# A mixture-of-experts and linear-recurrence layer on eight cores: a fifth place for raw weights, and GpSimd's weight parts taken three units ahead

## The chip, the cores and the metric

The kernel runs on all 8 NeuronCores of one Trainium2 chip. Each core does 512 of the 4,096 tokens with a copy of all weights, and no core waits for another. The metric is the device time of the slowest core, in microseconds (us); lower is better. Engines: PE is TensorE's matmul, ACT ScalarE, DVE VectorE, POOL GpSimd, SP SyncE, which here issues all DMAs.

## The reference

```
xn = layernorm(x)                                  # x: 16 x 256 x 128, float32
out = x + lru(xn) + ffn(xn)
lru: h[t] = lambda * h[t-1] + B_norm xn[t]   (complex, along each sequence of 256)
     out  = real(h C) + xn * D_skip
ffn: 64 experts (hidden width 88), top 8 of the best 4 of 8 groups, weights rw, plus a shared MLP
     routed = sum_e rw[t,e] * (silu(xn Wg[e]) * (xn Wu[e])) Wd[e]
     shared = (silu(xn Sg) * (xn Su)) Sd
```

All 64 experts are computed for all tokens; the routing weight (zero for most) multiplies the up product.

## The kernel before

**Units.** The hidden rows of all experts are laid out as 44 units of 128 rows, and the shared MLP makes two more of 88: 46 units (`U`), numbered 0 to 45. For each unit PE computes a gate product and an up product (`gate_and_up`), ACT applies silu to the gate in PSUM (`silu`, L577), DVE multiplies the up by the token's routing weight (`up`, L720) and then with the gate (`product`, L735), and PE adds the unit's down product to `p_y` (`down`). Four units make a group (`GU`), so there are groups 0 to 10; the first unit of group g is 2 + 4g. Group 4 is units 18 to 21, group 5 is 22 to 25.

**Slots.** Every engine runs the same loop over u, written out by hand. I call what an engine does for loop index u its slot u. PE's slot u holds gate and up of unit u and then the down of an earlier unit: `DOWN_TRAIL` puts it 4 units behind for u of 11 to 14 and 5 behind for u of 15 to 39.

**Split and full.** The data is float32. A product in "three passes" (L914 to L916) uses float32r parts: hi weight by hi data, lo weight by hi data, hi weight by lo data. For a weight block ("gate 4" is the gate block of group 4, 128 x 512) ACT casts the hi part (`block_hi`, L554) and POOL subtracts for the lo part (`block_lo`, L446). All gate and up products are done so. The down product of a group is either "split", with parts of the down block and of the hidden unit (`hi`, L588 on ACT, and lo on POOL, L479, or for even units from 16 on DVE, L829), or "full": one float32 matmul (L950, two records in the trace) with the raw weights. `FULL_GROUPS` names the full ones. The down block of group 4 has a slot in `SLOT_OF` (15), so its parts are made, though group 4 is full and nothing reads them.

**What sets the order.** `SLOT_OF` gives the slot in which ACT and POOL convert each block. ACT does in slot u silu(u), hi of a unit two or three behind (`HI_TRAIL`), and then the slot's block. POOL does lo(u), which waits for ACT's hi(u), and then the slot's block; so POOL comes to the block of slot u after ACT's slot u + 2. The recurrence's steps stand between, at the slots of three tables (`between` on POOL, `recurrence` on ACT and DVE).

**Rings.** Raw weights come in one DMA for each group from group 1 on (768 KB) into `raw_w`, of four places. SP waits until a place is free: until the lo parts of the old group are made and, for a full group, its last down is done (L383 to L388). The parts `w_hi` and `w_lo` have four places each of gate, up and down.

Of the kernel before, what the change touches and what calls it, by code (L numbers as in the profile page):

```python
# [18 lines left out]
F32R = mybir.dt.float32r  # L19
# [5 lines left out]
P = 128  # L25
# [30 lines left out]
def build(nc, x_tok, x_feat, small, shared_down, lru_mats, routed, out):  # L56
# [5 lines left out]
    GROUPS, _, KINDS, GU, _ = routed.shape  # L62
# [5 lines left out]
    W = GU * P  # L68
# [8 lines left out]

    HI_TRAIL = ((16, 3), (U, 2))
    DOWN_TRAIL = ((7, 7), (10, 6), (11, 5), (15, 4), (40, 5), (U, 4))
    FULL_GROUPS = (0, 1, 4, 6, 8, GROUPS - 1)  # L80
    W_RING = 4
    RAW_RING = 4
    HALF_T = T // 2
    assert D == P and R * E == P and SUB * E <= 512

# [1 line left out]
    with ctx:  # L87
        def sb(name, shape, dt=F32):
            return ctx.enter_context(nc.sbuf_tensor(name, shape, dt))
# [39 lines left out]
        raw_lru = sb("raw_lru", [P, 4, P])  # L129
        lru_w = [sb(f"lru_w_{h}", [P, 4, P], F32R) for h in ("hi", "lo")]  # L130
        raw_w = sb("raw_w", [P, RAW_RING, KINDS, W])
        w_parts = [sb(f"w_{h}", [P, W_RING, KINDS, W], F32R) for h in ("hi", "lo")]

        up_w = sb("up_w", [P, UP_RING, T])
        hid = sb("hid", [P, RING, T])
# [22 lines left out]
        def part(k):  # L158
# [79 lines left out]
        def block_part(b, h):  # L238

            i, kind = divmod(b, KINDS)  # L240
            return w_parts[h][:, i % W_RING, kind, :]

        def raw_block(b):
            i, kind = divmod(b, KINDS)
            return raw_w[:, i % RAW_RING, kind, :]

        def unit_weights(u, kind):

            if u >= SC:
                i, c = divmod(u - SC, GU)  # L250
                return [w[:, i % W_RING, kind, c * P:(c + 1) * P] for w in w_parts]
            return [w[:, kind, u * SH:(u + 1) * SH] for w in shared]

        def full_down(u):
# [12 lines left out]

        FULL = [u for u in range(U) if u < SC or (u - SC) // GU in FULL_GROUPS]
        SPLIT = [u for u in range(U) if u not in FULL]
        HEAD_BLOCKS = [0, 1, 3, 4, 6, 7]  # L270
        SLOT_OF = {9: 7, 10: 8, 8: 9, 11: 10, 12: 12, 13: 13, 14: 15} | {
            b: (b // KINDS - 1) * GU + b % KINDS + (b // KINDS == GROUPS - 2)
            for b in range(5 * KINDS, BLOCKS) if b % KINDS < 2 or b // KINDS not in FULL_GROUPS}
        LATER_BLOCKS = sorted(SLOT_OF, key=SLOT_OF.get)
# [94 lines left out]
        def _(sp):  # L369
# [29 lines left out]
        def _(pool):  # L399
# [132 lines left out]
            def state_lo_im():  # L532
                state_lo(1)

            between = {9: gamma, 15: clamp, 18: re_cos, 20: im_sin, 22: im_cos, 23: re_sin,
                       29: out_re_cos, 31: out_im_sin, 33: out_re_sin, 35: out_im_cos, 37: state_lo_re,
                       40: state_lo_im}
            for u in range(EARLY, U - GU):
                if u in POOL_LO:
                    lo(u)  # L540
                for b in slot_blocks(u):
                    block_lo(b)
                if u in between:
                    between[u]()

        @block.scalar
        def _(act):
# [93 lines left out]
            def state_hi_im():  # L641
                state_hi(1)

            recurrence = {6: weight_out, 11: angle, 13: turns, 14: whole_turns, 23: decay_table, 18: sine, 19: cosine,
                          20: drive_tables, 38: state_hi_re, 41: state_hi_im}
            DRIVE_OUT_SLOTS = [11, 13]

            def lru_hi():
# [21 lines left out]
        def _(dve):  # L670
# [162 lines left out]
            angle, turns, less = (angles[:, k, :] for k in range(3))  # L833
# [23 lines left out]
            def carry():  # L857
# [2 lines left out]
                                         ALU.mult, ALU.add).then_inc(carried_ready, 1)  # L860

            recurrence = {15: [(turned, "less_a")], 16: [(turned, "less_b")],
                          24: [(rotated, "in_re")], 26: [(rotated, "in_im")],
                          27: [(scan, 0, 0), (scan, 0, 1)], 28: [(scan, 1, 0)], 29: [(scan, 1, 1)],
                          35: [(rotated, "h_re")], 39: [(rotated, "h_im")], 41: [(carry,)]}
            for u in range(EARLY, U):
                up(u)
                for f, *k in recurrence.get(u, []):
# [214 lines left out]
```

## Time and profile before

| what | value |
|---|---|
| time, median of 3 runs (lowest to highest) | 119.87 us (119.69 to 120.03) |
| the profiled execution's own time, and its span on core 2, the slowest | 119.88 us, 118.1 us |
| spans of the 8 cores | 116.7 to 118.1 us |
| busy: PE, DVE, POOL, ACT | 112.4, 86.9, 81.3, 63.6 us |
| granted TensorE clock | 1.0 on seven cores, 0.999 on core 0 |

The time holds some 1.8 us around the span. A busy PE is not one at its peak: its record of a matmul runs into the next one's, so the pace is read from start to start. In a timeline row stand the start, the duration, engine, line, operation, output<-inputs, and in brackets an idle time before it with what ended it.

### The profile page before, as it was taken

Reading aid. Unit: us, or ns where it says so; the run is one execution under the profiler, and the core shown is the slowest. Engines: PE = TensorE matmul, PEld = TensorE weight load, DVE = VectorE, ACT = ScalarE, POOL = GpSimd, SP = SyncE. Lnnn points to the kernel's source line nnn. Section 1 sums busy time; section 2 is a strip of 40 time slices with the busy share of each in tenths; the row PEclk is TensorE's granted clock in tenths of the full one; section 3 lists DMA queues with packets and bytes.
Section 4 is the critical chain, followed back from the end, with each engine's and each line's share of the span. In section 5 each row is a group of like instructions: output and inputs, shape, how many; then the busy total and the mean of one; then the engine's idle time right before and its main releaser. Section 6 shows DMA issues by size and latency. Waiting matters only on the chain.

```text
span 118.1 us, 1499 instructions; the slowest of 8 cores (116.7 to 118.1 us)
## 1 busy us (share of the span) xinstructions
PE 112.4 (95%) x444; PEld 79.3 (67%) x444; DVE 86.9 (74%) x170; ACT 63.6 (54%) x120; POOL 81.3 (69%) x81
## 2 busy tenths in 40 slices
PE   6999999999999999599999999999999899999990
PEld 2357688566577678388777587876688575788770
DVE  0676994899624679665776899999899579898522
ACT  4038998474153989609837741726763613752100
POOL 4256999999700789997999879870849996553000
PEclk9999999999999999999999999999999999999999
DMA  2999980000250089700000019400034000000002
GB/s 86 124 311 287 330 308 4 0 0 6 29 237 0 0 283 233 289 0 6 0 0 0 0 31 329 176 0 0 6 96 171 0 0 0 0 0 0 0 0 89
DMA packets 2842, 10.12 MB, mean 86 GB/s; under 512 B 315, under 2 KB 1043, under 8 KB 2835
## 3 DMA queue, kind: packets, MB, share of 16 engines
q1 hardware_dynamic: 2835, 10.04, 27.5%
q8 instruction: 3, 0.05, 0.2%
q14 instruction: 4, 0.03, 0.1%
HBM read 9.78 MB, written 0.26 MB: 85 GB/s over the span
## 4 chain that ended last, share of the span: by engine, by line
PE 78%; POOL 11%; issue 4%; DMA 3%; DVE 1%; ACT 1%; SPq 0%; POOLq 0%; DVEq 0%
PE p_y L950 17%; PE p_u L914 8%; PE p_u L916 8%; PE p_u L915 7%; PE p_g L916 6%; PE p_g L915 6%; PE p_g L914 6%; POOL w_lo L446 5%; POOL hid_lo L479 4%; PE p_y L914 3%; PE p_y L916 3%; DMA x_in<-x_tok 3%; PE p_y L915 3%; PE p_s L914 2%; PE p_s L916 2%
## 5 line engine op out<-in xcount | busy, mean ns | idle before, releaser
L446 POOL TENSOR_TENSOR w_lo<-raw_w,w_hi 128x512 fp32r<-128x512 f32 x28 | 37.3, 1349 | 1.7 <-ACT w_hi L554 1.7
L720 DVE TENSOR_TENSOR up_w<-p_u,weight_T 128x512 f32<-128x512 f32 x41 | 28.0, 684 | 14.2 <-PE p_u L916 12.2
L577 ACT ACTIVATE p_g<-p_g 128x512 f32<-128x512 f32 x34 | 19.9, 585 | 22.6 <-PE p_g L916 22.6
L479 POOL TENSOR_TENSOR hid_lo<-hid,hid_hi 128x512 fp32r<-128x512 f32 x13 | 17.1, 1318 | 18.4 <-ACT hid_hi L588 18.4
L950 PE MATMUL p_y<-hid,raw_w 128*128 128x512 f32 x44 | 22.1, 592 | 0.0
L554 ACT CAST w_hi<-raw_w 128x512 fp32r<-128x512 f32 x28 | 17.4, 620 | 5.7 <-DMA raw_w<-routed 5.7
L914 PE MATMUL p_g<-x_hi,w_hi 128*128 128x512 f32 x37 | 20.3, 548 | 0.0
L914 PE MATMUL p_u<-x_hi,w_hi 128*128 128x512 f32 x44 | 17.9, 407 | 1.7 <-POOL w_lo L446 1.7
L735 DVE TENSOR_TENSOR hid<-p_g,up_w 128x512 f32<-128x512 f32 x26 | 17.9, 688 | 1.3 <-DVE up_w L720 0.5
L916 PE MATMUL p_u<-x_lo,w_hi 128*128 128x512 f32 x44 | 17.4, 396 | 0.0
L915 PE MATMUL p_u<-x_hi,w_lo 128*128 128x512 f32 x44 | 17.3, 394 | 0.0
L916 PE MATMUL p_g<-x_lo,w_hi 128*128 128x512 f32 x37 | 14.6, 394 | 0.0
L915 PE MATMUL p_g<-x_hi,w_lo 128*128 128x512 f32 x37 | 14.5, 392 | 0.0
L914 PEld LDWEIGHTS p_u<-x_hi,w_hi 128*128 128x128 f32 x44 | 8.3, 188 | 5.0 <-POOL w_lo L446 3.4
L914 PEld LDWEIGHTS p_g<-x_hi,w_hi 128*128 128x128 f32 x37 | 7.0, 188 | 4.9 <-issue 2.4
L950 PEld LDWEIGHTS p_y<-hid,raw_w 128*128 128x128 f32 x44 | 8.2, 188 | 2.7 <-issue 1.0
L915 PEld LDWEIGHTS p_g<-x_hi,w_lo 128*128 128x128 f32 x37 | 7.0, 189 | 4.3 <-issue 3.4
L916 PEld LDWEIGHTS p_u<-x_lo,w_hi 128*128 128x128 f32 x44 | 8.2, 187 | 2.0
L915 PEld LDWEIGHTS p_u<-x_hi,w_lo 128*128 128x128 f32 x44 | 8.3, 188 | 1.7
L916 PEld LDWEIGHTS p_g<-x_lo,w_hi 128*128 128x128 f32 x37 | 6.9, 187 | 1.6
L914 PE MATMUL p_y<-hid_hi,w_hi 128*128 128x512 f32 x20 | 8.0, 400 | 0.0
L916 PE MATMUL p_y<-hid_lo,w_hi 128*128 128x512 f32 x20 | 7.9, 393 | 0.0
(168 smaller groups left out, 178.6 us busy)
## 6 DMA issues: line engine op xcount, KB each, us to landing
raw_w<-routed SPq DMA_DIRECT2D x10, 768.0 KB, 8.1
raw_w<-routed SPq DMA_DIRECT2D x1, 512.0 KB, 7.1
x_in<-x_tok SPq DMA_DIRECT2D x2, 128.0 KB, 3.2
raw_w<-routed SPq DMA_DIRECT2D x1, 256.0 KB, 8.7
raw_lru<-lru_mats SPq DMA_DIRECT2D x1, 256.0 KB, 8.8
x_res<-x_feat SPq DMA_DIRECT2D x1, 256.0 KB, 12.9
y_feat<-early_up SPq DMA_DIRECT2D x2, 128.0 KB, 1.8
small_in<-small SPq DMA_DIRECT2D x1, 242.0 KB, 5.4
```

The lines of the kernel that those rows point to most:

```text
L446: pool.tensor_tensor(block_part(b, 1), raw_block(b), block_part(b, 0).bitcast(F32), ALU.subtract).then_inc(w_lo_ready, 1)
L479: pool.tensor_tensor(hid_parts[1][:, u % RING, :], hid[:, u % RING, :], hid_parts[0][:, u % RING, :].bitcast(F32), ALU.subtract).then_inc( ...
L554: act.copy(block_part(b, 0), raw_block(b)).then_inc(w_hi_ready, 1)
L577: act.activation(early_silus[u][0:rows(u), :] if u < EARLY else gate, gate, ACT.Silu).then_inc(silu_ready, 1)
L720: dve.tensor_tensor(up_w[:, u % UP_RING, :], banks[UP_BANK[u]][:, :], weight_T[:, :], ALU.mult).then_inc(up_ready, 1)
L735: dve.tensor_tensor(hid_place(u), banks[GATE_BANK[u]][:, :], up_w[:, u % UP_RING, :], ALU.mult).then_inc(hid_ready, 1)
L914: pe.matmul(out_, w_hi, m_hi, start=start, stop=False)
L915: pe.matmul(out_, w_lo, m_hi, start=False, stop=False)
L916: return pe.matmul(out_, w_hi, m_lo, start=False, stop=stop)
L950: pe.matmul(p_y[:, :], full_down(u), hid_place(u), start=first, stop=last).then_inc(y_done, 1)
```

## The change

1. `RAW_RING` goes from 4 places to 5, so groups 0 to 4 load without a wait, and the load of group g waits for group g - 5.
2. Group 4 leaves `FULL_GROUPS`: its four downs become split, and hi and lo parts of hidden units 18 to 21 are made.
3. The down parts get rings of their own (`down_parts`, three places, counted over the split groups 2, 3, 4, 5, 7, 9), and `w_parts` holds gate and up alone. The hi part of down 5 now waits for the down of unit 13, where before it waited for unit 9.
4. The blocks of group 4 move from slots 12, 13, 15 to 11, 12, 13.
5. POOL takes the block of slot u + 3 in its slot u (`POOL_AHEAD`); slot 9 takes slots 9 to 12 at once, ahead of the small `gamma` steps.
6. The recurrence's steps from ACT's sine on move one to three slots later on the three engines.

```diff
-    FULL_GROUPS = (0, 1, 4, 6, 8, GROUPS - 1)
+    FULL_GROUPS = (0, 1, 6, 8, GROUPS - 1)
+    SPLIT_GROUPS = [i for i in range(GROUPS) if i not in FULL_GROUPS]
+    DOWN_RING = 3
+    POOL_AHEAD = 3
     W_RING = 4
-    RAW_RING = 4
+    RAW_RING = 5
...
         def block_part(b, h):
             i, kind = divmod(b, KINDS)
+            if kind == 2:
+                return down_parts[h][:, SPLIT_GROUPS.index(i) % DOWN_RING, :]
             return w_parts[h][:, i % W_RING, kind, :]
...
-        SLOT_OF = {9: 7, 10: 8, 8: 9, 11: 10, 12: 12, 13: 13, 14: 15} | {
+        SLOT_OF = {9: 7, 10: 8, 8: 9, 11: 10, 12: 11, 13: 12, 14: 13} | {
...
-            if i >= W_RING:
-                eng.wait_ge(u_ready if kind < 2 else y_done, last_unit(i - W_RING) + 1)
+            if kind < 2 and i >= W_RING:
+                eng.wait_ge(u_ready, last_unit(i - W_RING) + 1)
+            if kind == 2 and SPLIT_GROUPS.index(i) >= DOWN_RING:
+                eng.wait_ge(y_done, last_unit(SPLIT_GROUPS[SPLIT_GROUPS.index(i) - DOWN_RING]) + 1)
...
-            between = {9: gamma, 15: clamp, 18: re_cos, 20: im_sin, 22: im_cos, 23: re_sin,
+            between = {9: gamma, 15: clamp, 20: re_cos, 21: im_sin, 22: im_cos, 24: re_sin,
...
-                for b in slot_blocks(u):
-                    block_lo(b)
+                if u < 2 * GU + 1:
+                    slots = [u]
+                elif u == 2 * GU + 1:
+                    slots = range(u, u + POOL_AHEAD + 1)
+                else:
+                    slots = [u + POOL_AHEAD]
+                for slot in slots:
+                    for b in slot_blocks(slot):
+                        block_lo(b)
```

Later on the three engines: DVE's rotation sums of the input from slots 24, 26 to 27, 29, its scans from 27 to 29 to 30 to 32, its output sums from 35, 39 to 37, 40; ACT's sine, cosine and tables from 18, 19, 20 to 20, 21, 22.

**POOL, the stretch of slots 7 to 15, before.** `w_lo` is a block's lo part, `hid_lo` a hidden unit's, `cols` the gamma steps, `angles` the clamp of the recurrence's angle.

```order
L439 TENSOR_SCALAR cols<-cols 128x1 [waits rates_step]
L441 TENSOR_TENSOR cols<-cols 128x1 [waits rates_step]
L479 TENSOR_TENSOR hid_lo<-hid,hid_hi 128x512 [waits hi_ready]
L446 TENSOR_TENSOR w_lo<-raw_w,w_hi 128x512 [waits w_hi_ready]
L479 TENSOR_TENSOR hid_lo<-hid,hid_hi 128x512 [waits hi_ready] x2
L446 TENSOR_TENSOR w_lo<-raw_w,w_hi 128x512 [waits u_ready,w_hi_ready]
L479 TENSOR_TENSOR hid_lo<-hid,hid_hi 128x512 [waits hi_ready]
L446 TENSOR_TENSOR w_lo<-raw_w,w_hi 128x512 [waits u_ready,w_hi_ready]
L479 TENSOR_TENSOR hid_lo<-hid,hid_hi 128x512 [waits hi_ready] x2
L446 TENSOR_TENSOR w_lo<-raw_w,w_hi 128x512 [waits y_done,w_hi_ready]
L485 TENSOR_SCALAR angles<-angles 128x256 [waits angle_step]
L446 TENSOR_TENSOR w_lo<-raw_w,w_hi 128x512 [waits u_ready,w_hi_ready]
```

**The same stretch in the changed kernel** (`down_lo` is a down block's lo part).

```order
L454 TENSOR_TENSOR w_lo<-raw_w,w_hi 128x512 [waits u_ready,w_hi_ready] x2
L445 TENSOR_SCALAR cols<-cols 128x1 [waits rates_step]
L447 TENSOR_SCALAR cols<-cols 128x1 [waits rates_step]
L449 TENSOR_TENSOR cols<-cols 128x1 [waits rates_step]
L487 TENSOR_TENSOR hid_lo<-hid,hid_hi 128x512 [waits hi_ready]
L454 TENSOR_TENSOR down_lo<-raw_w,down_hi 128x512 [waits w_hi_ready]
L487 TENSOR_TENSOR hid_lo<-hid,hid_hi 128x512 [waits hi_ready] x3
L454 TENSOR_TENSOR w_lo<-raw_w,w_hi 128x512 [waits u_ready,w_hi_ready]
L487 TENSOR_TENSOR hid_lo<-hid,hid_hi 128x512 [waits hi_ready]
L454 TENSOR_TENSOR w_lo<-raw_w,w_hi 128x512 [waits u_ready,w_hi_ready]
L487 TENSOR_TENSOR hid_lo<-hid,hid_hi 128x512 [waits hi_ready]
L454 TENSOR_TENSOR down_lo<-raw_w,down_hi 128x512 [waits y_done,w_hi_ready]
```

Gate 4 and up 4 (the first two rows with u_ready) stood behind the hid_lo of units 12 and 13; now they are ahead of all hidden parts. Gate 5 and up 5 stood behind hid_lo of unit 15 and later; now they are behind those of 13 and 14, and down 5 is ahead of the clamp.

**ACT, slots 18 to 21, before** (`p_s` is the gate bank of units 19 and 23; `nsin_t` the sine).

```order
L577 ACTIVATE p_g<-p_g 128x512 [waits g_ready]
L588 CAST hid_hi<-p_g 128x512 [waits y_done,hid_ready]
L554 CAST w_hi<-raw_w 128x512 [waits y_done,raw_loaded5]
L593 ACTIVATE nsin_t<-angles 128x256 [waits angle_step]
L594 ACTIVATE angles<-angles 128x256
L577 ACTIVATE p_s<-p_s 128x512 [waits g_ready]
L588 CAST hid_hi<-hid 128x512 [waits y_done,hid_ready]
```

**The same in the changed kernel.**

```order
L592 ACTIVATE p_g<-p_g 128x512 [waits g_ready]
L603 CAST hid_hi<-p_g 128x512 [waits y_done,hid_ready]
L569 CAST down_hi<-raw_w 128x512 [waits y_done,raw_loaded5]
L592 ACTIVATE p_s<-p_s 128x512 [waits g_ready]
L603 CAST hid_hi<-hid 128x512 [waits y_done,hid_ready]
L592 ACTIVATE p_g<-p_g 128x512 [waits g_ready]
L603 CAST hid_hi<-p_g 128x512 [waits y_done,hid_ready]
L569 CAST w_hi<-raw_w 128x512 [waits u_ready,raw_loaded6]
L608 ACTIVATE nsin_t<-angles 128x256 [waits angle_step]
L609 ACTIVATE angles<-angles 128x256
```

The sine, which waits for POOL's clamp, stood ahead of silu 19. Now it is behind silus 19 and 20, the casts of hidden units 17 and 18 (the latter one of the four new ones) and the cast of gate 6.

**POOL, slots 20 to 23, in the changed kernel**: `lru` are the four rotations of the recurrence's input, rows of `w_lo` are gate 7 and up 7, and the second `hid_lo` is of unit 23.

```order
L501 TENSOR_TENSOR lru<-lru,gcos_t 128x512 [waits tables_ready,drive_moved]
L487 TENSOR_TENSOR hid_lo<-hid,hid_hi 128x512 [waits hi_ready]
L454 TENSOR_TENSOR w_lo<-raw_w,w_hi 128x512 [waits u_ready,w_hi_ready]
L501 TENSOR_TENSOR lru<-lru,gnsin_t 128x512 [waits rotate_step]
L454 TENSOR_TENSOR w_lo<-raw_w,w_hi 128x512 [waits u_ready,w_hi_ready]
L501 TENSOR_TENSOR lru<-lru,gcos_t 128x512 [waits rotate_step]
L487 TENSOR_TENSOR hid_lo<-hid,hid_hi 128x512 [waits hi_ready]
```

Each weight part here is taken three slots before its old place, with the hidden unit of a later slot behind it.

## Rows read from the trace of the kernel before

**Rows 1.** The page, part 1: busy time and share of the span.
```profile
PE 112.4 (95%) x444; PEld 79.3 (67%) x444; DVE 86.9 (74%) x170; ACT 63.6 (54%) x120; POOL 81.3 (69%) x81
```
**Rows 2.** PE's waits: us in total, times, longest.
```profile
PE p_u L914 <- POOL w_lo L446: 1.7, 2, 1.2
```
**Rows 3.** Timeline, all engines, 46.8 to 50.2 us: around up 18.
```profile
46.02 1.56 POOL L479 TENSOR_TENSOR hid_lo<-hid,hid_hi 128x512 fp32r<-128x512 f32 x1
...
46.82 0.39 PE L914 MATMUL p_g<-x_hi,w_hi 128*128 128x512 f32 x1
...
47.28 0.40 PE L916 MATMUL p_g<-x_lo,w_hi 128*128 128x512 f32 x1
47.55 1.26 POOL L446 TENSOR_TENSOR w_lo<-raw_w,w_hi 128x512 fp32r<-128x512 f32 x1
...
48.86 0.50 PE L914 MATMUL p_u<-x_hi,w_hi 128*128 128x512 f32 x1 [1.18 <-POOL w_lo L446]
```
**Rows 4.** PE's timeline from 56 and from 91 us: gates of 22, 23, 38, 39.
```profile
56.61 0.39 PE L914 MATMUL p_g<-x_hi,w_hi 128*128 128x512 f32 x1
...
58.91 0.40 PE L914 MATMUL p_s<-x_hi,w_hi 128*128 128x512 f32 x1
...
91.50 0.39 PE L914 MATMUL p_g<-x_hi,w_hi 128*128 128x512 f32 x1
...
94.35 0.40 PE L914 MATMUL p_s<-x_hi,w_hi 128*128 128x512 f32 x1
```
**Rows 5.** PE's timeline, 50 to 70 us: gate 19, downs 14, 15, 18, 22.
```profile
50.35 0.40 PE L914 MATMUL p_s<-x_hi,w_hi 128*128 128x512 f32 x1
...
51.74 0.40 PE L914 MATMUL p_y<-hid_hi,w_hi 128*128 128x512 f32 x1
...
53.83 0.40 PE L914 MATMUL p_y<-hid_hi,w_hi 128*128 128x512 f32 x1
...
60.31 1.02 PE L950 MATMUL p_y<-hid,raw_w 128*128 128x512 f32 x2
...
69.30 0.40 PE L914 MATMUL p_y<-hid_hi,w_hi 128*128 128x512 f32 x1
```
**Rows 6.** POOL's timeline, 87 to 96 us: lo(33) and gate 9.
```profile
87.31 1.29 POOL L479 TENSOR_TENSOR hid_lo<-hid,hid_hi 128x512 fp32r<-128x512 f32 x1 [1.96 <-ACT hid_hi L588]
88.56 1.75 POOL L446 TENSOR_TENSOR w_lo<-raw_w,w_hi 128x512 fp32r<-128x512 f32 x1
```
**Rows 7.** ACT's timeline, 46 to 55 us: silu 18, down 5's cast, sine.
```profile
47.72 0.58 ACT L577 ACTIVATE p_g<-p_g 128x512 f32<-128x512 f32 x1 [0.32 <-PE p_g L916]
...
48.69 0.63 ACT L554 CAST w_hi<-raw_w 128x512 fp32r<-128x512 f32 x1
52.97 0.42 ACT L593 ACTIVATE nsin_t<-angles 128x256 f32<-128x256 f32 x1 [3.65 <-POOL angles L485]
```
**Rows 8.** POOL's timeline from 27 us: three weight parts in a row.
```profile
27.06 3.78 POOL L446 TENSOR_TENSOR w_lo<-raw_w,w_hi 128x512 fp32r<-128x512 f32 x3
```
**Rows 9.** Groups by line: DVE's lo parts; busy us, mean ns, idle before.
```profile
L829 DVE TENSOR_TENSOR hid_lo<-p_g,hid_hi 128x512 fp32r<-128x512 f32 x7 | 4.8, 685 | 2.4 <-ACT hid_hi L588 2.4
```
**Rows 10.** SP's timeline, 38 to 42 us: the loads of groups 5, 6 and 7.
```profile
39.39 2.54 SPq L389 DMA_DIRECT2D raw_w<-routed  x3
```
**Rows 11.** The page, part 6: the longest transfer, KB, median us to landing.
```profile
x_res<-x_feat SPq DMA_DIRECT2D x1, 256.0 KB, 12.9
```
**Rows 12.** PE's timeline from 110 us: the start of `join`.
```profile
110.76 0.68 PE L914 MATMUL p_s<-state_hi,lru_w_hi 128*128 128x256 f32 x1
```
**Rows 13.** DVE's timeline, 68 to 92 us: rotation sums and scans.
```profile
68.87 0.95 DVE L846 TENSOR_TENSOR lru<-lru 128x512 f32<-128x512 f32 x1
...
74.57 0.68 DVE L854 TENSOR_TENSOR_SCAN lru<-decay,lru 128x256 f32<-128x256 f32 x1
...
76.34 1.79 DVE L854 TENSOR_TENSOR_SCAN lru<-decay,lru 128x256 f32<-128x256 f32 x1
...
87.54 1.62 DVE L846 TENSOR_TENSOR lru<-lru 128x512 f32<-128x512 f32 x1
```

More of the change, by code:

```diff
@@ L131, in build @@
         raw_w = sb("raw_w", [P, RAW_RING, KINDS, W])
-        w_parts = [sb(f"w_{h}", [P, W_RING, KINDS, W], F32R) for h in ("hi", "lo")]
+        w_parts = [sb(f"w_{h}", [P, W_RING, 2, W], F32R) for h in ("hi", "lo")]
+        down_parts = [sb(f"down_{h}", [P, DOWN_RING, W], F32R) for h in ("hi", "lo")]
         up_w = sb("up_w", [P, UP_RING, T])
@@ L250, in unit_weights @@
                 i, c = divmod(u - SC, GU)
-                return [w[:, i % W_RING, kind, c * P:(c + 1) * P] for w in w_parts]
+                return [block_part(i * KINDS + kind, h)[:, c * P:(c + 1) * P] for h in range(2)]
             return [w[:, kind, u * SH:(u + 1) * SH] for w in shared]
@@ L533, in state_lo_im @@
                 state_lo(1)
-            between = {9: gamma, 15: clamp, 18: re_cos, 20: im_sin, 22: im_cos, 23: re_sin,
-                       29: out_re_cos, 31: out_im_sin, 33: out_re_sin, 35: out_im_cos, 37: state_lo_re,
-                       40: state_lo_im}
+            between = {9: gamma, 15: clamp, 20: re_cos, 21: im_sin, 22: im_cos, 24: re_sin,
+                       31: out_re_cos, 33: out_im_sin, 34: out_re_sin, 36: out_im_cos, 38: state_lo_re,
+                       41: state_lo_im}
             for u in range(EARLY, U - GU):
@@ L642, in state_hi_im @@
                 state_hi(1)
-            recurrence = {6: weight_out, 11: angle, 13: turns, 14: whole_turns, 23: decay_table, 18: sine, 19: cosine,
-                          20: drive_tables, 38: state_hi_re, 41: state_hi_im}
+            recurrence = {6: weight_out, 11: angle, 13: turns, 14: whole_turns, 23: decay_table, 20: sine, 21: cosine,
+                          22: drive_tables, 39: state_hi_re, 42: state_hi_im}
             DRIVE_OUT_SLOTS = [11, 13]
@@ L862, in _ @@
             recurrence = {15: [(turned, "less_a")], 16: [(turned, "less_b")],
-                          24: [(rotated, "in_re")], 26: [(rotated, "in_im")],
-                          27: [(scan, 0, 0), (scan, 0, 1)], 28: [(scan, 1, 0)], 29: [(scan, 1, 1)],
-                          35: [(rotated, "h_re")], 39: [(rotated, "h_im")], 41: [(carry,)]}
+                          27: [(rotated, "in_re")], 29: [(rotated, "in_im")],
+                          30: [(scan, 0, 0), (scan, 0, 1)], 31: [(scan, 1, 0)], 32: [(scan, 1, 1)],
+                          37: [(rotated, "h_re")], 40: [(rotated, "h_im")], 42: [(carry,)]}
             for u in range(EARLY, U):
```

## The prediction

> **What bounds the kernel now.** I read the busy shares first. PE is busy for 95% of the span [rows 1], the others for 74% or less. So the question is in which places PE does not run at its own pace. The waits name one releaser in the body of the kernel: up products that wait for a weight block's lo part on POOL, 1.7 us in two waits [rows 2]. The timeline shows the first. Gate 18's last pass starts at 47.28; up 18 starts only at 48.86, just after POOL has made the lo part of up 4, begun at 47.55, right behind a hidden unit's lo part begun at 46.02 [rows 3]. Nothing was missing for that part: its cast was long done, and it stood in POOL's queue behind lo(13).
>
> I price the waits from gate start to gate start, since one wait also delays the pass behind it. A unit with a split down takes 53.83 - 51.74 = 2.09 us when nothing waits [rows 5]. Units 18, 22 and 38 take 50.35 - 46.82 = 3.53, 58.91 - 56.61 = 2.30 and 94.35 - 91.50 = 2.85 us [rows 3 to 5]. Above 2.09 that is 1.44 + 0.21 + 0.76 = **2.41 us**. The middle one is too small for the table of waits, but it is also an up product on POOL's part (up 5). I looked at PE's starts one by one from 21 us to the end, and these are the only three places.
>
> The third wait shows the pattern best. POOL sat idle for 1.96 us until lo(33) could be made at 87.31, while gate 9 stood behind it, and came at 88.56 with no wait for its cast [rows 6]; a rotation and then up 9 followed.
>
> **The change, part by part.** Times below are on the clock of the profiled execution. Up to gate 18, at 46.82, PE has nothing to gain or lose; after it the changed kernel's PE should go on at 2.09 a unit: gate of unit 18 + n at 46.82 + 2.09n, to unit 31.
>
> *POOL takes blocks three slots ahead, and group 4 early.* This removes the waits, if POOL gets there. Three parts in a row take 3.78 us, 1.26 each from start to start [rows 8]. Gate 4 and up 4 are cast in slots 11 and 12, six units ahead of up 18, and POOL has nothing else then. With these two gone from between them, lo(13) is made by about 46, where it began before [rows 3], and gate 5, lo(14) and up 5 follow: ready at 47.2 and 49.8, wanted at 55.2 and 55.9. Group 9's blocks are cast in slots 33 and 34 and wanted in slot 38: some 9 us later, with at most five instructions (6.3 us) before them on POOL. All three waits go: **-2.41**.
>
> The price is that a hidden unit's lo part now stands behind a block of a later slot. The tightest place that I find is lo(23). Gate 24 starts at 46.82 + 6 x 2.09 = 59.36 and ends some 0.86 later, as gate 18 does (its last pass at 47.28 lasts 0.40 [rows 3]). ACT starts silu there and gets to the third instruction 0.97 us after silu's start, which then lasts 0.63 [rows 7]: gate 7 is cast at 60.26 + 0.97 + 0.63 = 61.9. POOL waits for it, and then has gate 7, a rotation, up 7, a rotation and lo(23): 5 x 1.26 = 6.3, so lo(23) is ready at 68.2. PE wants it for down 23 in slot 28: 46.82 + 10 x 2.09 + 1.40 (gate and up) = 69.1. Slack 0.9 us. For lo(25), three instructions on, it is 72.0 against 73.3. I price it at nothing; bounds: nothing, or, if all five instructions took the longest time seen for a part, 1.75 instead of 1.26 [rows 3, 6, 8], 5 x 0.49 = 2.45, less the slack: +1.5. I take nothing, since rows 8 are the nearest (parts in a row, nothing of the recurrence on DVE beside them): DVE's first rotation sum is in slot 27, near the end of this chain.
>
> *Group 4 split.* Four full downs become three passes. From down 18 to down 22, four units take 69.30 - 60.31 = 8.99, 2.25 each [rows 5], against 2.09. PE gains 4 x 0.16 = **0.63 us**. The hidden parts have to be made for that: four casts on ACT, two lo parts on POOL (2 x 1.26) and two on DVE (2 x 0.69 [rows 9]). The block's parts cost nothing more, since down 4's were made already. DVE's slots 19 and 21 hold up, product and a lo part, three instructions of about 0.7, just 2.1. ACT's fullest slot is 20: silu, cast 18, cast of gate 6, sine and its partner, about 2.3 against 2.09; slot 21 makes it good. Hidden unit 18 is cast as ACT's second instruction of slot 20, which gate 20 opens at 51.86: cast by 53.0, lo part by 53.8 [rows 7, 9]; gate 22, which takes its bank over, starts at 55.2. If these covers failed, PE would wait for the excess alone, a few tenths.
>
> *Raw ring of five.* Group 4 arrives earlier, and groups 8 to 10 no longer wait for downs far behind. PE's waits name no transfer, so this gains nothing by itself; it lets gate 4 be cast in slot 11. Group 6's load now goes out where group 5's did, at 39.4 [rows 10], and those of groups 7, 8 and 9 right behind it. It is first cast in ACT's slot 20, near 52.9: 13.5 us later, more than the longest transfer of the trace, 12.9 [rows 11]. Nothing.
>
> *Down ring of three.* Down 5's cast, at 48.69 now [rows 7], must wait for down 13, which ends at 46.82 + 1.40 + 0.86 = 49.1. ACT stands for 0.4 us; silu 19 is queued behind it but its gate ends only at 49.8. POOL takes the block at 51.0. Nothing.
>
> *The recurrence's steps.* The sine stalls ACT for 3.65 us, with silu 19 behind it [rows 7]. In its new slot the clamp (POOL near 52.6) is ahead of it (ACT near 53.5). PE did not wait for that stall, so no gain. DVE's output sum in slot 37 has to wait for POOL's rotation until about 91.2, some 1.8 us, but up 37 is out by then, and product 37, behind it, is wanted only five slots on. The last state part now stands behind lo(41), which follows gate 43 (at 101.0) by silu, cast and lo part; with its own 1.3 to 1.75 it is made near 106, and the join, at 110.76 [rows 12] less 3.0, wants it at 107.7. Nothing, with 1.7 us to spare.
>
> **Sum**: 119.88 - 2.41 - 0.63 = **116.84 us** against the profiled execution's own time, which is 0.01 above the median of 119.87. The tail, behind the last product, is as before.
>
> **Rivals.**
>
> *A. POOL is late for lo(23) or lo(25).* For: the slack of 0.9 rests on a chain of ten instructions. Against: one long instruction among the five costs 0.49 at most and leaves slack. Between nothing and +1.5: the time is 117.2 to 118.3, say **117.8**. Chance 0.15.
>
> *B, the other side: DVE becomes the bound in slots 27 to 32.* There it does two rotation sums and four scans beside its 13 other instructions. Alone a sum takes 0.95 and a scan 0.68; beside a POOL instruction 1.62 and 1.79 [rows 13]. Unhindered, the second sum ends near 74, and two ups, two products, three scans and lo(30) (8 x 0.66) bring DVE to 79.3; gate 34 wants lo(30) at 80.3. If all six collide, DVE is later by 2 x 0.67 + 4 x 1.11 = 5.8 us, against that 1.0 in hand. PE then waits 4.8: 116.84 + 4.8 = **121.6**. It comes out slower than before once more than 1.0 + 3.0 + 0.4 = 4.4 of the 5.8 are spent, that is with five of the six hit. Against: by the sums above POOL has nothing to do between 74.5 and 81, where the scans fall. By the Trainium skill (SBUF — State Buffer, "SBUF: two separate sides") the port pair that the two engines share is "an exclusive lock, not a bandwidth split", so a DVE instruction with two SBUF inputs fully blocks against one of GpSimd's. By that rule each hit costs up to a whole POOL instruction, and the trace agrees: 1.79 against 0.68. Chance 0.06: two thirds of it slower, the rest near no change, at 119.6 or so.
>
> *C. Part of the change does not act.* Should ACT, not POOL's order, be what makes group 9's parts late (rows 6 show no wait for the cast of gate 9, so I doubt it), the third wait would stay: **117.6**. Chance 0.05.
>
> **How the numbers follow.** Forecast 0.74, A 0.15, B 0.06, C 0.05. The likeliest time is 116.84. Below, the range takes in the scatter of the runs, 0.2 to either side, and a little for a head that starts earlier: 116.5. Above, it reaches through C and most of A: 118.0. Left out are a little of the forecast, the end of A, and B. A difference within 0.3% (0.36 us) is about what a measurement of this kernel cannot tell from none. Faster needs under 119.5: all but B and a little, 0.93; same 0.03; slower 0.04.
>
> **What would show it.** In the changed profile: no PE wait for `w_lo` in the body; gate to gate 2.09 for units 18 to 30 throughout, with no L950 matmul between downs 10 and 25; POOL's long idle time ahead of hid_lo of unit 10 filled by gate 4 and up 4; no ACT wait at the sine nor for raw_w; `join` near 107.7. I am wrong if PE shows a wait for hid_lo near 69 or 73 (A), or for a bank that DVE frees near 80, with scans of 1.7 (B), or if the span falls by under 2.5 us with no wait to see.

## The result, and the profile after

The changed kernel takes 116.81 us (median of 4 runs, 116.50 to 117.19) against 119.85 for the kernel before on the same chip: ratio 0.9747, interval 0.9715 to 0.978. The forecast was 116.84. That it was met to 0.03 us is luck, since the four runs lie up to 0.7 us apart. The profiled execution took 116.74, with a span of 114.9. Executions in which one die ran over 1% longer at a lower granted clock are left out of the ratios, here and below.

Most comparisons below use one stretch that repeats to within 0.1 us from core to core. I call it **the body**: from the start of gate 18 to the start of the last downs (the line behind `last_downs`). Before, it lasts 66.63 us (46.82 to 113.45), after 63.56 (46.78 to 110.34), on the other cores up to 63.66. The 3.0 to 3.1 us between them are the 2.41 + 0.63 of the forecast. The head, up to gate 18, is the same to 0.04 us on the slowest core of each; over the cores it lasts 45.4 to 46.8 us before and 45.8 to 46.8 after.

The page's parts 1 and 4 of the changed kernel: busy time, and who holds the chain that ended last.

```profile
PE 110.3 (96%) x448; PEld 80.3 (70%) x448; DVE 85.4 (74%) x172; ACT 66.2 (58%) x124; POOL 82.8 (72%) x83
...
PE 91%; DMA 3%; DVE 2%; POOL 1%; SPq 0%; issue 0%; DVEq 0%
```

PE is busy for 96% where it was for 95% [rows 1], though the span is shorter by 3 us. Part 4 says it more sharply: the same line before read `PE 78%; POOL 11%; issue 4%`. POOL has all but left the chain. All waits of PE that the changed kernel's table lists:

```profile
PE p_y L909 <- DVE zeros L686: 1.2, 1, 1.2
PE p_u L921 <- DVE x_norm L719: 0.7, 1, 0.7
```

Both are in the head. The waits of [rows 2] are gone, and with them the third. PE's timeline of the changed kernel (start, length, line, tile), at the places of [rows 3]:

```profile
46.78 0.39 PE L929 MATMUL p_g<-x_hi,w_hi 128*128 128x512 f32 x1
...
47.47 0.40 PE L929 MATMUL p_u<-x_hi,w_hi 128*128 128x512 f32 x1
...
48.87 0.39 PE L929 MATMUL p_s<-x_hi,w_hi 128*128 128x512 f32 x1
...
69.04 0.40 PE L929 MATMUL p_y<-hid_hi,down_hi 128*128 128x512 f32 x1
...
107.65 0.68 PE L929 MATMUL p_s<-state_hi,lru_w_hi 128*128 128x256 f32 x1
```

Up 18 starts right behind gate 18 instead of 1.2 us later, and gate 19 follows gate 18 by 2.09. So do the other gates up to unit 31, each behind its forerunner. Down 23 is at 69.04 (forecast 69.1), the join at 107.65 (107.7).

### The profile page after: what moved, and what is told of

Its sections match the earlier page's. It is cut to its first block, busy times and chain, and to the rows that moved or that the text cites. A ratio compares the mean times of both kernels' runs of the same rounds, so it can differ in the third digit from the quotient of the medians.

```text
span 114.9 us, 1518 instructions; the slowest of 8 cores (114.2 to 114.9 us)
## 1 busy us (share of the span) xinstructions
PE 110.3 (96%) x448; PEld 80.3 (70%) x448; DVE 85.4 (74%) x172; ACT 66.2 (58%) x124; POOL 82.8 (72%) x83
## 4 chain that ended last, share of the span: by engine, by line
PE 91%; DMA 3%; DVE 2%; POOL 1%; SPq 0%; issue 0%; DVEq 0%
PE p_y L965 15%; PE p_u L931 9%; PE p_u L929 9%; PE p_u L930 9%; PE p_g L931 8%; PE p_g L929 8%; PE p_g L930 8%; PE p_y L929 5%; PE p_y L931 5%; PE p_y L930 5%; DMA x_in<-x_tok 3%; PE p_s L929 2%; PE p_s L931 2%; PE p_s L930 2%; POOL rstd L424 1%; DVE x_norm L719 1%
## 5 line engine op out<-in xcount | busy, mean ns | idle before, releaser
L454 POOL TENSOR_TENSOR w_lo<-raw_w,w_hi 128x512 fp32r<-128x512 f32 x22 | 29.1, 1326 | 12.4 <-ACT w_hi L569 12.4
L487 POOL TENSOR_TENSOR hid_lo<-hid,hid_hi 128x512 fp32r<-128x512 f32 x15 | 19.5, 1300 | 6.3 <-ACT hid_hi L603 6.2
L929 PE MATMUL p_g<-x_hi,w_hi 128*128 128x512 f32 x37 | 19.1, 516 | 0.0
L965 PE MATMUL p_y<-hid,raw_w 128*128 128x512 f32 x36 | 18.0, 592 | 0.0
L750 DVE TENSOR_TENSOR hid<-p_g,up_w 128x512 f32<-128x512 f32 x24 | 16.5, 689 | 0.7
L569 ACT CAST w_hi<-raw_w 128x512 fp32r<-128x512 f32 x22 | 13.7, 624 | 0.0
L844 DVE TENSOR_TENSOR hid_lo<-p_g,hid_hi 128x512 fp32r<-128x512 f32 x9 | 6.2, 688 | 5.0 <-ACT hid_hi L603 4.9
L929 PE MATMUL p_y<-hid_hi,down_hi 128*128 128x512 f32 x24 | 9.6, 401 | 0.0
L931 PE MATMUL p_y<-hid_lo,down_hi 128*128 128x512 f32 x24 | 9.4, 393 | 0.0
L930 PE MATMUL p_y<-hid_hi,down_lo 128*128 128x512 f32 x24 | 9.3, 387 | 0.0
```

The costliest lines, as they stand in the source:

```text
L487: pool.tensor_tensor(hid_parts[1][:, u % RING, :], hid[:, u % RING, :], hid_parts[0][:, u % RING, :].bitcast(F32), ALU.subtract).then_inc( ...
L569: act.copy(block_part(b, 0), raw_block(b)).then_inc(w_hi_ready, 1)
L750: dve.tensor_tensor(hid_place(u), banks[GATE_BANK[u]][:, :], up_w[:, u % UP_RING, :], ALU.mult).then_inc(hid_ready, 1)
L844: dve.tensor_tensor(hid_parts[1][:, u % RING, :], hid_place(u), hid_parts[0][:, u % RING, :].bitcast(F32), ALU.subtract).then_inc(lo_dve, 1)
L929: pe.matmul(out_, w_hi, m_hi, start=start, stop=False)
L930: pe.matmul(out_, w_lo, m_hi, start=False, stop=False)
```

## What stood near the edge

POOL's timeline of the changed kernel, at the new places of the weight parts (in brackets the idle time before, and who ended it):

```profile
34.45 1.28 POOL L454 TENSOR_TENSOR w_lo<-raw_w,w_hi 128x512 fp32r<-128x512 f32 x1 [2.36 <-ACT w_hi L569]
36.00 1.29 POOL L454 TENSOR_TENSOR w_lo<-raw_w,w_hi 128x512 fp32r<-128x512 f32 x1 [0.27 <-ACT w_hi L569]
...
61.87 1.29 POOL L454 TENSOR_TENSOR w_lo<-raw_w,w_hi 128x512 fp32r<-128x512 f32 x1 [1.13 <-ACT w_hi L569]
...
66.88 1.30 POOL L487 TENSOR_TENSOR hid_lo<-hid,hid_hi 128x512 fp32r<-128x512 f32 x1
68.13 1.74 POOL L454 TENSOR_TENSOR down_lo<-raw_w,down_hi 128x512 fp32r<-128x512 f32 x1
```

Gate 4 and up 4 are made at 34 to 37.3, some ten us before they are wanted. The chain to lo(23) begins at 61.87 (forecast 61.9) and ends at 66.88 + 1.30 = 68.18 (68.2): slack 0.86. The part right behind it took 1.74, hit by DVE's sum; lo(23) just escaped. For lo(25) that hit counts: it ends at 72.39 where the forecast had 72.0, and down 25 starts at 73.22, so its slack is 0.83 and not 1.3. There are two tight places, not one.

ACT in the changed kernel, against the stalls of [rows 7]:

```profile
49.12 0.62 ACT L569 CAST down_hi<-raw_w 128x512 fp32r<-128x512 f32 x1 [0.36 <-PE p_y L931]
...
53.33 0.43 ACT L608 ACTIVATE nsin_t<-angles 128x256 f32<-128x256 f32 x1
```

The cast of down 5 waits 0.36 us for down 13 (forecast 0.4, at 49.1). The sine does not wait at all.

DVE in the changed kernel, at rival B's place: the first rotation sum, three of the four scans, lo(30), and later the first output sum.

```profile
68.01 0.71 DVE L861 TENSOR_TENSOR lru<-lru 128x512 f32<-128x512 f32 x1
...
74.12 2.35 DVE L869 TENSOR_TENSOR_SCAN lru<-decay,lru 128x256 f32<-128x256 f32 x2
...
77.58 0.67 DVE L869 TENSOR_TENSOR_SCAN lru<-decay,lru 128x256 f32<-128x256 f32 x1
...
78.76 0.67 DVE L844 TENSOR_TENSOR hid_lo<-p_g,hid_hi 128x512 fp32r<-128x512 f32 x1
...
91.08 1.76 DVE L861 TENSOR_TENSOR lru<-lru 128x512 f32<-128x512 f32 x1 [1.63 <-POOL lru L501]
```

One scan was hit (1.77; the pair's 2.35 is 1.77 and a plain one, overlapping), against the six hits that B counted. lo(30) ends at 79.43 (forecast 79.3), gate 34 starts at 80.25. That this margin came out is in part luck, for two errors cancel: the forecast had the second rotation sum end near 74 and no POOL work beside the scans, but the sum ended at 72.94, 1.1 earlier, and the first scan met POOL's last weight part (until 75.34) and lost 1.1. Otherwise the forecast's picture holds in the changed kernel. What the time of two kernels cannot tell is which parts of the change earned it, and whether the covers that I priced at nothing do any work.

## The experiments

The first four (group 4 full, no look-ahead, a ring of four, old slots) ran while the chip granted a clock of 0.81 in stretches, so their times are longer by some 2 us, the kernel before among them (121.78). On cores 4 to 7 the stretch lies before the body, from about 15 to 30 us. On cores 0 to 3 it ends near 24 us, and in most of these profiles it comes back for 6 to 10 us between 44 and 56 us, largely inside the body. It does so in the kernel with group 4 full too, where PE waits for nothing. So for these four I compare ratios, and bodies on cores 4 to 7. Two rows of the kernel with group 4 full, the same window on core 0 and on core 4 (the last three numbers are PE's granted clock, the DMA share and GB/s):

```profile
46.00:54.00 8.00, 8.00 (x33) 6.57 (x33) 6.32 (x11) 5.47 (x11) 8.00 (x8) 0.86 0.23 78
46.00:54.00 8.00, 8.00 (x36) 6.45 (x35) 7.41 (x12) 6.17 (x13) 7.91 (x7) 1.00 0.59 190
```

**The changed kernel again**, in the second series.

> The changed kernel itself once more, since the chip of the first four experiments granted a lower clock in one stretch. Ratio to the kernel before 0.975 (0.972 to 0.978), and from gate 18's start to the start of the last downs 63.56 us, as in the first profile, against 66.63 before.

Measured: 117.2 us, ratio 0.975 (0.9721 to 0.978), body 63.56 to 63.66. The body can be trusted to 0.1 us.

### Taking one part out of the changed kernel

**Group 4 full again.**

```diff
-    FULL_GROUPS = (0, 1, 6, 8, GROUPS - 1)
-    SPLIT_GROUPS = [i for i in range(GROUPS) if i not in FULL_GROUPS]
+    FULL_GROUPS = (0, 1, 4, 6, 8, GROUPS - 1)
+    SPLIT_GROUPS = [i for i in range(GROUPS) if i not in FULL_GROUPS or i == 4]
```

> The changed kernel with group 4 full again (its down parts are still made, as in the kernel before; everything else as changed). My theory, that a split down saves PE 0.155 us and its extra hidden parts are covered: 116.8 + 0.6 = 117.4 us, downs 18 to 21 as single float32 matmuls, four units at 2.25 us, no wait of PE anywhere. Rival, that the hidden parts of units 18 to 21 cost elsewhere what PE gains: 116.8, no difference.

Measured: ratio 0.9826 (0.9801 to 0.9852); body 64.21 to 64.25 on cores 4 to 7, longer by 0.6, and no new wait. From gate 23 to gate 28, where PE's slots hold the four downs, it takes 11.08 instead of 10.44. On cores 0 to 3 the body is 64.8, by the lower clock shown above. The term 4 x 0.16 = 0.63 is confirmed by itself.

**No look-ahead on POOL.**

```diff
-    POOL_AHEAD = 3
+    POOL_AHEAD = 0
```

> The changed kernel with POOL_AHEAD = 0: POOL takes a block in its own slot again, all other parts of the change stay. If the look-ahead carries the whole 2.4 us of removed waits: 119.2 us, with waits of 1 us and more for up 4 and up 9 as before. My own count of POOL's queue says that most of the first wait is gone by group 4's earlier slots alone, and leaves waits of a few tenths at down 14, up 5, up 7 and up 9: 117.1 us (116.9 to 117.9).

Measured: 119.89 and 120.35 us in the two executions that can be compared, 0.984 to 0.988 of the kernel before (without an interval); body 64.94 to 64.97 on cores 4 to 7: longer by 1.3 to 1.4. From gate to gate, units 19, 33 and 38 take 2.56, 2.59 and 2.59 instead of 2.09 to 2.25. PE's waits without look-ahead:

```profile
PE p_y L929 <- POOL hid_lo L487: 0.2, 1, 0.2
PE p_u L929 <- POOL w_lo L454: 0.2, 1, 0.2
```

My +0.3 was too little, the rival's +2.4 too much. The other parts of the change, without any look-ahead, remove about half of what the three waits cost. That it is the earlier slots of group 4's blocks among them is not shown by itself.

**A ring of four.**

```diff
-    RAW_RING = 5
+    RAW_RING = 4
```

> The changed kernel with RAW_RING = 4. My theory, that no transfer was on PE's path: 116.8 us (to 117.0), though ACT waits again for raw_w, about 1.5 us at gate 4 (landing near 35.4) and about 1.8 us at gate 10 (loaded only after down 29, near 83, landing near 88). Rival, that the fifth place is what lets POOL run ahead: a wait of PE near up 18 or up 42, 117.5 us or more.

Measured: ratio 0.9806 (0.9783 to 0.9829), and yet the body is 63.56 to 63.66 on six cores, unchanged (the other two, 64.3, have the low clock in it). The loss lies before it: on the slowest core gate 14 to gate 15 takes 3.33 instead of 2.48. On the others it takes 2.63 to 3.55, by when the load lands. With the ring of four, ACT waits for the load of group 4:

```profile
ACT w_hi L569 <- DMA raw_w<-routed: 3.2, 3, 1.5
```

POOL's and PE's timeline of the same kernel:

```profile
38.15 2.72 POOL L454 TENSOR_TENSOR w_lo<-raw_w,w_hi 128x512 fp32r<-128x512 f32 x2 [5.46 <-ACT w_hi L569]
...
41.98 1.28 POOL L487 TENSOR_TENSOR hid_lo<-hid,hid_hi 128x512 fp32r<-128x512 f32 x1
...
43.41 0.47 PE L929 MATMUL p_y<-hid_hi,down_hi 128*128 128x512 f32 x1 [0.60 <-POOL hid_lo L487]
```

POOL's slot 9 takes gate 4, up 4 and the gamma steps ahead of lo(10). If gate 4 comes late, POOL stands 5.46 us in front of it, and lo(10), for which nothing is missing, stands behind. The fifth place, which I priced at nothing because PE's waits before named no transfer, is worth 0.85 us here on the slowest core (0.1 to 1.1 over the cores).

**The recurrence at its old slots.**

```diff
-            between = {9: gamma, 15: clamp, 20: re_cos, 21: im_sin, 22: im_cos, 24: re_sin,
+            between = {9: gamma, 15: clamp, 18: re_cos, 20: im_sin, 22: im_cos, 23: re_sin,
...
-                          27: [(rotated, "in_re")], 29: [(rotated, "in_im")],
-                          30: [(scan, 0, 0), (scan, 0, 1)], 31: [(scan, 1, 0)], 32: [(scan, 1, 1)],
+                          24: [(rotated, "in_re")], 26: [(rotated, "in_im")],
+                          27: [(scan, 0, 0), (scan, 0, 1)], 28: [(scan, 1, 0)], 29: [(scan, 1, 1)],
```

and likewise ACT's tables and the later steps.

> The changed kernel with the recurrence's steps at their old slots on ACT, DVE and POOL. My prediction priced moving them at nothing, since the sine's stall of ACT did not reach PE before. With group 4 split there is a new user behind the stall: the cast of hidden unit 18, whose lo part gate 22 waits for. By the trace's durations that part would be ready near 56.9 against 55.1: a wait of PE of 1.8 us before gate 22, time 118.6 us (118.3 to 119.5). Rival, the price of nothing: 116.8 us.

Measured: ratio 1.0214 (1.0192 to 1.0235), slower than the kernel before; body 68.9 to 69.2, longer by 5.3 to 5.6 (5.5 on cores 4 to 7), three times what I expected. PE's waits with the old slots:

```profile
PE p_g L929 <- DVE hid_lo L844: 1.7, 1, 1.7
PE p_g L929 <- DVE hid L750: 1.6, 1, 1.6
...
PE p_s L929 <- DVE hid L750: 1.1, 1, 1.1
```

PE waits for banks that DVE empties, nowhere for POOL. The first wait is the one that I had expected, at its size: gate 21 to gate 22 takes 3.93, 1.84 too long. ACT stood 3.21 us for POOL's clamp, and the cast of hidden unit 18, its lo part on DVE and gate 22 follow each other (ACT, DVE, PE):

```profile
54.81 0.42 ACT L608 ACTIVATE nsin_t<-angles 128x256 f32<-128x256 f32 x1 [3.21 <-POOL angles L493]
...
57.39 0.58 ACT L603 CAST hid_hi<-p_g 128x512 fp32r<-128x512 f32 x1
...
58.00 0.69 DVE L844 TENSOR_TENSOR hid_lo<-p_g,hid_hi 128x512 fp32r<-128x512 f32 x1 [1.20 <-ACT hid_hi L603]
...
58.83 0.47 PE L929 MATMUL p_g<-x_hi,w_hi 128*128 128x512 f32 x1 [1.68 <-DVE hid_lo L844]
```

The larger rest comes later, mostly from gate 29 to gate 31 (7.20 instead of 4.18). The timelines of the same kernel (POOL, DVE, PE) show who made DVE late there:

```profile
73.91 1.29 POOL L501 TENSOR_TENSOR lru<-lru,gnsin_t 128x512 f32<-128x512 f32 x1
...
75.23 1.76 DVE L861 TENSOR_TENSOR lru<-lru 128x512 f32<-128x512 f32 x1 [4.26 <-POOL lru L501]
76.91 0.68 DVE L750 TENSOR_TENSOR hid<-p_g,up_w 128x512 f32<-128x512 f32 x1
...
77.73 0.47 PE L929 MATMUL p_g<-x_hi,w_hi 128*128 128x512 f32 x1 [1.55 <-DVE hid L750]
```

POOL's last rotation of the input now has weight parts and hidden parts of later slots before it, so it ends only at 75.2. DVE's second rotation sum waits 4.26 us for it. The product behind it in DVE's queue would have emptied `p_g`; it comes at 76.91, and PE's next gate starts 0.8 later. The scans then follow in a crowd. Each wait is in order, and no engine is too busy.

### Adding one part to the kernel before

**The look-ahead alone** (ring of four, group 4 full, old slots).

```diff
-                for b in slot_blocks(u):
-                    block_lo(b)
+                if u < 2 * GU + 1:
+                    slots = [u]
+                elif u == 2 * GU + 1:
+                    slots = range(u, u + 4)
+                else:
+                    slots = [u + 3]
+                for slot in slots:
+                    for b in slot_blocks(slot):
+                        block_lo(b)
```

> The kernel before with POOL's look-ahead of three slots alone (no fifth raw place, group 4 full, old slots). The three waits for w_lo should be gone: -2.4. But after the experiment with old slots I expect POOL's last rotation of the input near 70.3 us, where DVE's second sum stands in slot 26 from about 66: DVE waits 4 us and PE then 0.5 to 1.2 us before gate 30 or 31. Together -1.4 us, 118.4 us on a chip on which the kernel before takes 119.85 (ratio 0.988, 0.98 to 0.998). If the old slots only hurt together with the split of group 4: ratio 0.980 and no such wait.

Measured: 121.89 us, ratio 1.0131 (1.0076 to 1.0186): **slower** than before, where I expected a gain of 1.4. The body is 67.4 to 68.0, longer by 0.8 to 1.3. PE's waits with the look-ahead alone:

```profile
PE p_s L921 <- DVE hid L742: 1.2, 1, 1.2
...
PE p_g L921 <- DVE hid L742: 0.5, 1, 0.5
PE p_y L921 <- POOL hid_lo L479: 0.3, 1, 0.3
```

The wait for `w_lo` [rows 2] is gone, as wanted. Two waits for DVE behind the rotation sum have taken its place, by the second chain of the experiment before. One for lo(17) on POOL has too, behind ACT's sine, which stood 4.65 us for the clamp, by the first.

**The look-ahead and the recurrence's new slots**, and nothing else: the diff just shown, and the three tables as in the changed kernel.

> The kernel before with POOL's look-ahead and the recurrence's new slots, without the fifth raw place and with group 4 full. The look-ahead alone made the kernel slower, by waits of PE for products that stood on DVE behind a rotation sum of slot 26. If the new slots are what makes the look-ahead pay: no such wait, and none for w_lo; gate 18 to the last downs 64.25 us, as with group 4 full in the changed kernel, against 66.63 before and 67.6 with the look-ahead alone; ratio 0.980 (0.977 to 0.984). If the fifth place is needed as well: a wait near down 10 or up 18 of 0.5 us and more, ratio 0.985 or above.

Measured: ratio 0.9845 (0.9813 to 0.9878), body 64.58 to 64.62; I expected 64.25. The wait for DVE is gone. What is 0.35 too long is one place, down 15: gate 20 to 21 takes 2.45. Its lo(15) ends a row of POOL instructions without a gap from 43.35 us on, and one of them, of 1.50 us, is the lo part of down 4, which nothing reads while group 4 is full; without it there should be no wait (not tried). Gate 14 to gate 15 takes 2.49 here with a ring of four. Only gate 4 stands ahead of lo(10) in this kernel, and up 4 behind it. So it is with the earlier slots of group 4's blocks that the fifth place is needed, and not by the look-ahead alone. Against the look-ahead alone, the new slots bring 2.8 us or more.

### Doubling a suspected cost

**One more instruction of 1.26 us on POOL ahead of gate 7's lo part**: it uses up the slack of lo(23).

```diff
+                for _ in range(1 if b == 21 else 0):
+                    pool.tensor_tensor(spare[:, _, :], raw_block(b), block_part(b, 0).bitcast(F32), ALU.subtract)
```

> The changed kernel with one more subtraction of 1.26 us on POOL just ahead of gate 7's lo part (into a spare tile that nothing reads). This tests the slack of 0.9 us that I gave lo(23): it should then end near 69.4 against down 23's 69.04, a wait of PE of 0.4 us there, and nearly nothing at down 25: +0.45 us (0.3 to 0.9) from gate 18 to the end. If POOL were the bound from there on, the whole 1.26; if my slack were far too small, nothing.

Measured: ratio 0.9829 (0.9796 to 0.9861); body 64.56 to 64.65, longer by 1.0, where I expected 0.45. POOL, DVE and PE with the added instruction:

```profile
68.15 1.72 POOL L490 TENSOR_TENSOR hid_lo<-hid,hid_hi 128x512 fp32r<-128x512 f32 x1
...
68.02 0.72 DVE L864 TENSOR_TENSOR lru<-lru 128x512 f32<-128x512 f32 x1
...
69.93 0.50 PE L932 MATMUL p_y<-hid_hi,down_hi 128*128 128x512 f32 x1 [0.71 <-POOL hid_lo L490]
```

The slack was read rightly: 1.27 of delay less 0.86 of slack is 0.4. The other half is a collision: the delayed lo(23) falls on DVE's sum and takes 1.72 instead of 1.30, and down 23 starts at 69.93, 0.9 later than at 69.04.

**Three more** of them at the same place.

> The changed kernel with three more subtractions of 1.26 us on POOL ahead of gate 7's lo part (one more cost 0.98 us: 0.87 at down 23). With the slack of 0.9 used up, each further one should cost PE its full 1.26: 0.98 + 2.5 = 3.5 us from gate 18 to the end (3.0 to 4.2), ratio 1.004, so that three small instructions undo the whole change. If PE had other slack behind down 23: about 2.5.

Measured: ratio 1.0195 (1.0158 to 1.0232), slower than before; body longer by 4.9 on five cores and by 6.1 to 6.3 on three; I expected 3.5. Down 23 starts at 72.37, 3.33 later than in the changed kernel. Most of the rest is the clock, shown in the last section.

**Four more ahead of up 8's lo part**: work for POOL beside DVE's scans, the condition of rival B.

> The changed kernel with four more subtractions on POOL ahead of up 8's lo part (into a spare tile), so that POOL is busy from 74 to 80 us, beside DVE's scans, and otherwise not late for anything: rival B of the prediction, made on purpose. By an exclusive lock three more scans take 1.8 instead of 0.67 us; lo(30) comes near 81.6 against gate 34's 80.25, a wait of 1.4 us for PE, and 0 to 0.3 at gate 36: +1.4 to 1.7 us. If the two engines only shared bandwidth, or the scans had more slack than I count: under 0.5 us.

Measured: ratio 0.9825 (0.9795 to 0.9855), body longer by 1.15 to 1.2. POOL, DVE and PE with the four added:

```profile
74.22 5.79 POOL L456 TENSOR_TENSOR spare<-raw_w,w_hi 128x512 fp32r<-128x512 f32 x4
...
74.29 3.40 DVE L872 TENSOR_TENSOR_SCAN lru<-decay,lru 128x256 f32<-128x256 f32 x2
...
78.79 1.77 DVE L872 TENSOR_TENSOR_SCAN lru<-decay,lru 128x256 f32<-128x256 f32 x1
...
81.06 0.67 DVE L847 TENSOR_TENSOR hid_lo<-p_g,hid_hi 128x512 fp32r<-128x512 f32 x1
...
81.88 0.47 PE L932 MATMUL p_g<-x_hi,w_hi 128*128 128x512 f32 x1 [0.90 <-DVE hid_lo L847]
```

Three of four scans are hit (the pair takes 3.40), two more than in the changed kernel; lo(30) ends at 81.73 instead of 79.43, and PE waits 0.90 for the bank. From gate 33 to 34 that is 1.45 us more, of which the next unit gives 0.33 back: less than the 1.4 to 1.7 that I expected. So rival B's mechanism is real, with its place and price nearly as written (each hit 1.0 to 1.1 us, 0.8 in hand), and it stayed away because POOL has nothing to do from 75.34 on.

### Going on: group 8 split as well

**Only that.**

```diff
-    FULL_GROUPS = (0, 1, 6, 8, GROUPS - 1)
+    FULL_GROUPS = (0, 1, 6, GROUPS - 1)
```

> The changed kernel with group 8 (units 34 to 37) split as well, nothing else moved. PE's own work falls by another 0.62 us. But lo(35) now stands on POOL behind a rotation and is ready near 95.3 against 94.7, lo(36) on DVE behind the output sum, near 94.1 against gate 40's 93.3, and lo(37) near 97.9 against 97.5: waits of 0.8 to 1.4 us. Time 116.8 + 0.2 to 0.8, ratio 0.977 to 0.982, no gain. If those have slack: 116.2, ratio 0.970.

Measured: ratio 0.982 (0.9791 to 0.985), body 64.31 to 64.40: longer by 0.7 than the changed kernel's, although PE has less work. Its row in the waits:

```profile
PE p_g L929 <- DVE hid_lo L844: 1.0, 1, 1.0
```

**With the late steps moved to suit it**: group 8's down block is taken in slot 32, the output's rotations stand at 31, 33, 36 and 38, and one state part on each of ACT and POOL and DVE's first output sum stand a slot later.

> The same, with what stands ahead of the new hidden parts moved: down 8 converted in slot 32, POOL's output rotations at slots 31, 33, 36, 38, DVE's first output sum at slot 38, the casts of the state at 40 and 42. Everything should then be there 0.5 us or more before PE wants it: the full 0.62 us, 116.2 us, ratio 0.970 (0.967 to 0.974), gate 18 to the last downs 62.95 us. Rival: lo(37) or down 42 and the join wait for POOL, and nothing is gained: 0.975.

Measured: 116.67 us, ratio 0.9717 (0.9687 to 0.9747); body 62.95 to 63.05, shorter by 0.6 than the changed kernel's, as expected. Its waits of PE in the body:

```profile
PE p_u L929 <- POOL w_lo L454: 0.2, 1, 0.2
```

The body shows the gain over the changed kernel; the two ratios, 0.9717 and 0.9747, have intervals that overlap. This version has the shortest body of the study.

## Why the prediction was right, and where its prices were not

The body of each variant, in us, from its trace:

| kernel | body |
|---|---|
| before | 66.6 |
| + look-ahead | 67.4 to 68.0 |
| + look-ahead and new slots | 64.6 |
| + ring of five, down ring, group 4's blocks early (group 4 full) | 64.2 |
| + group 4 split (the change) | 63.6 |
| + group 8 split, steps moved | 63.0 |

- **The three waits, -2.41, and the split, -0.63.** Both as forecast. The split was measured alone (0.6). All three waits are gone in the changed kernel. Pricing them from gate to gate was the step that carried most: the table of waits gave 1.7 for what cost 2.41.
- **The slack of lo(23), 0.9.** Measured at 0.86 and confirmed by the added instruction. That of lo(25) was 0.83, not 1.3: the forecast had no hit on the block between. My bound for its failure left out that a late instruction may also hit one that it had missed; that was half of the cost.
- **The recurrence's steps moved: "Nothing".** As a difference between the two kernels this came true, in the sense that the move costs nothing. As a price of the step it failed. I weighed only the stall that it removes on ACT in the kernel *before*. The look-ahead makes POOL's rotations later, and then the old slots put DVE's sums, and with them the products behind, in a wait. The old slots cost 5.5 us in the changed kernel, 1.8 of them by the sine's stall and the cast of unit 18 behind it, and 2.8 or more on the kernel before. The look-ahead without it is slower than doing nothing. The forecast asked whether each part fits in the new order, and never what the look-ahead needs from the others.
- **Raw ring of five: "Nothing".** The same failure, smaller: 0.85 us. The forecast said that the fifth place lets gate 4 be cast in slot 11, but gave that no price. Slot 9 puts two blocks before lo(10), so their load has become something that PE waits for behind two other engines.
- **Down ring, lo parts of group 4, loads of group 6.** In the trace as forecast, most to 0.3 us where a number was given (down 5's lo part is taken at 51.27 for 51.0, up 5's is ready at 50.06 for 49.8); the last state part is ready at 105.55 for 106. No experiment undid the down ring by itself, so its worth stays open.
- **The rivals.** A and C did not happen, nor did B. A's and B's mechanisms appear once their condition is made (the added instructions). The chance for the forecast rested on margins of 0.8 to 1.3 us; the real ones are 0.82 to 0.86, the one at lo(30) partly by luck.
- **The experiments' own expectations.** Eight sizes missed: without look-ahead (1.3 for 0.3), ring of four (0.85 for nothing, where its rival was right), old slots (5.5 for 1.8), look-ahead alone (wrong in sign), look-ahead and new slots (body 64.6 for 64.25), one more (1.0 for 0.45), three more (5 to 6 for 3.5), four beside the scans (1.2 for 1.4 to 1.7). All but the last put the cost too low. I added one delay to one slack, and what followed was a second wait, a collision, or the clock. The look-ahead alone is the same error with a sign: I subtracted the waits removed and undercounted those made.

By the Trainium skill (SBUF — State Buffer, "SBUF: two separate sides"), quoted in the prediction, two such instructions of DVE and GpSimd exclude each other. The added instructions agree: a scan of 0.67 becomes 1.77, and POOL's four beside the scans take 5.79 together, where three took 3.78 alone [rows 8]. So POOL pays too, if less.

## What to carry to other kernels

When an engine with an in-order queue is told to work ahead, list what now stands *behind* the early work, and follow it through the next queue: here a rotation on POOL, a sum on DVE, a product, a PSUM bank, PE. A part of a change that costs nothing and removes no wait that can be seen may be the part without which the others lose; price it by leaving it out of the *new* order. And take margins from start to start, then ask what the late instruction would collide with.

## What the runs showed of the hardware

With three added instructions, PE stands 3.18 us for lo(23). The windows of that kernel, core 2 (stretch, length, busy us and count of PE, weight loads, DVE, ACT, POOL, then PE's granted clock):

```profile
66.00:69.00 3.00, 3.00 (x14) 2.25 (x12) 2.83 (x5) 1.58 (x3) 3.00 (x3) 1.00 0.00 0
69.00:72.00 3.00, 0.19 (x1) 0.00 (x0) 2.86 (x4) 0.63 (x2) 3.00 (x3) 0.90 0.00 0
72.00:75.00 3.00, 2.63 (x6) 2.15 (x7) 0.00 (x0) 0.00 (x0) 3.00 (x4) 0.50 0.00 0
75.00:78.00 3.00, 3.00 (x8) 2.31 (x7) 1.29 (x2) 1.11 (x2) 3.00 (x3) 0.50 0.00 0
78.00:81.00 3.00, 3.00 (x14) 2.38 (x13) 3.00 (x5) 0.66 (x2) 0.50 (x1) 0.96 0.01 3
```

From 66 to 69 PE runs 14 passes at full clock, 2.4 GHz. It then stands still, and when it starts again the granted clock is 0.50, 1.2 GHz, for some 6 us: passes start 0.43 us apart instead of 0.23, and only 8 fit in 3 us. Over the 5.7 us from 72.37 to 78.08 that loses 5.7 x (1 - 0.23 / 0.43) = 2.7 us, most of the 2.8 by which this core's body grew beyond the 3.33 of the delay. The cores differ: core 1 shows 0.74 and 0.69 in the same two stretches, but the clock falls on all eight. After the shorter stalls of the other experiments (0.7 to 1.7 us) no fall to 0.50 is seen; the 0.81 of the first series also comes where nothing waited. So the one long wait was followed by a loss nearly as large as itself. That the wait brought the fall about is argued from these rows, not tried apart; the kernel before and the changed one never stand that long in the body.
